# A cross-attention whose heads are weighed with the values as the stationary side

## Chip, cores and metric

The kernel runs on one Trainium2 chip, on 8 cores. Each core computes one of eight sequences by itself; nothing is exchanged. The metric is the device time of one execution, that of the slowest core, in microseconds.

## The reference

A residual stream x of 128 tokens with 128 features passes four gated stages: a cross-attention to a context of 77 tokens (16 heads of 64), six layers of local attention and feed-forward, a second cross-attention to the same context (16 heads of 8), and a mixture of eight experts. The change touches the second cross-attention only:

```python
def _L1_xattn_ref(q, k, v, Wq, bq, Wk, bk, Wv, bv, Wo, bo):
    qh = (q @ Wq + bq).reshape(B, LQ, HEADS, D_K).transpose(0, 2, 1, 3)      # HEADS 16, D_K 8
    kh = (k @ Wk + bk).reshape(B, LKV, HEADS, D_K).transpose(0, 2, 1, 3)     # LKV 77
    vh = (v @ Wv + bv).reshape(B, LKV, HEADS, D_K).transpose(0, 2, 1, 3)
    scores = jnp.einsum('bhqd,bhkd->bhqk', qh, kh) * scale
    attn = jax.nn.softmax(scores, axis=-1)
    out = jnp.einsum('bhqk,bhkd->bhqd', attn, vh)
    concat = out.transpose(0, 2, 1, 3).reshape(B, LQ, D_MODEL)               # D_MODEL 128
    return concat @ Wo + bo

x = x + jnp.tanh(g_xattn[1]) * _L1_xattn_ref(_layernorm(x), ctx_512, ctx_512, ...)
```

## The kernel before

The program is written engine by engine: TensorE, ScalarE, GpSimd, VectorE and the DMA queue of SyncE each have their own instruction stream, and semaphores tie them together. Everything is fp32, apart from the fills named below and the mask of the local layers. The whole kernel is one pass over eight blocks: block 0 is the first cross-attention, blocks 1 to 6 are the local layers, block 7 (`LAST`) is the second cross-attention; then come the experts. Within a block the heads go in eight groups `g` of two heads (`GH` is 2). In what order an engine issues the steps of a block is set by a table of due times (`SECOND_PLAN` for the last block, lines 141 to 153): `due` sorts the steps of each engine by them.

The second attention on the five engines, for each group:

- TensorE `scores` (line 583) makes the scores of two heads, 128 queries by 2 × 77 keys.
- VectorE `minimum` (line 1129) finds the row minima, ScalarE `exponent` (line 878) makes the exponents, one instruction a head.
- TensorE `transpose_probs` (line 600) turns the probabilities, so that keys lie on the partitions, and ScalarE `copy_probs` (line 886) copies them out of PSUM.
- TensorE `weigh_values` (line 623) multiplies: the stationary side is the turned probabilities of a head (77 × 128), the moving side the values of that head with a column of ones beside them (`values_c`, 77 × 9). So each query row gets eight weighed values and its sum.
- VectorE `invert_sums` (line 1139) takes the reciprocal of two sums a row, `divide_heads` (line 1151) multiplies 2 × 8 columns by them and writes them into `heads_c`.

When the last group is divided, TensorE turns `heads_c` (`transpose_heads`, line 636), ScalarE copies it out (`copy_heads`, line 895), and TensorE multiplies it with Wo (`output`, line 644). VectorE adds it to the stream (`gated`, line 1205) and normalises it (`turned_norm`, lines 1040 to 1047, the last of which writes the next tokens `x_t`).

TensorE also runs fills: `keep_warm` (line 477) issues matmuls of 512 bf16 columns whose result nobody reads. How many stand at which place is the table `WARM` (line 56): in the second attention two behind the queries, three ahead of scores 2 (behind the wait for the exponents of group 0), one ahead of the last weighing step, two ahead of the transpose of the heads and two ahead of the output matmul.

The values of the second attention are made in the first local layer, between its other steps: `later_values` (line 1073) on VectorE adds the bias and writes `values_c`. Its column of ones is set by GpSimd at the start of the program (line 991).

Of the kernel before, what the change touches and what calls it, by code (L numbers as in the profile page):

```python
# [28 lines left out]
P = 128  # L29
# [16 lines left out]
VB, VH = 2, 8  # L46
VD = VH * HD
# [8 lines left out]
WARM = {"start": 9, "keys": 8, "queries": 5, "values": 2, "drain": 2, "last_weights": 1, "second_norm": (4, 1, 1, 1),  # L56
        "second_queries": 2, "second_scores": 3, "expert_norm": (4, 1, 1, 2)}
# [52 lines left out]
def evenly(first, later):  # L110
# [39 lines left out]
    "invert_sums": (3353, 4744, 5172, 6542, 6970, 7631, 8329, 8990),  # L150
    "divide_heads": (3566, 4957, 5955, 6755, 7183, 7844, 9070, 9203),
# [65 lines left out]
def build(nc, t, out):  # L217
    ctx = ExitStack()
    with ctx:
# [59 lines left out]
        values_c = sb("values_c", [CTX, H, HC + 1])  # L279
# [15 lines left out]
        heads_c = sb("heads_c", [P, P])  # L295
# [72 lines left out]
        def keys_copy(a, h):  # L368

            r = slice(HD * h, HD * h + HD)  # L370
            return (head_keys_a[r, 4 * a:4 * a + 4, h, :],
                    ps[r, S + a, :].rearrange("p (j c) -> p j c", j=4)[:, :, 0:CTX])

# [63 lines left out]
        def _(pe):  # L437
# [164 lines left out]

            def weigh_values(blk, g):
                n, keys = G * blk + g, KEYS[blk]
                width = (HC if blk == LAST else HD) + 1
                pe.wait_ge(pt_sb, n + 1)
                if 0 < blk < LAST:
                    bank_read(blk, "weigh_values", g)
                elif blk == LAST:
                    if g >= 2:  # L610
                        pe.wait_ge(o_sb, n - 1)
                elif n >= 1:
                    pe.wait_ge(o_sb, n)
                if blk == 0 and g == 0:
                    pe.wait_ge(va_sb, 2)
                    pe.wait_ge(ones_sb, 4)
                elif 0 < blk < LAST:
                    pe.wait_ge(v_sb, VB * (blk - 1) + GH * g // VH + 1)
                elif blk == LAST and g == 0:
                    pe.wait_ge(vc_sb, 1)  # L620
                source = values_a if blk == 0 else values_c if blk == LAST else values
# [5 lines left out]
            def transpose_heads(blk, g):  # L627
                n = G * blk + g
                if blk == LAST and g < G - 1:
                    return  # L630
                pe.wait_ge(o_sb, n + 1)
                if 0 < blk < LAST:
# [3 lines left out]
                pe.transpose(heads_at(blk, g), heads_c[:] if blk == LAST else heads_out[:, n % 2, :], ident)\  # L636
# [22 lines left out]
            def attention(blk):  # L659
# [16 lines left out]
            def feed_forward(l):  # L676
# [34 lines left out]
                if l == 0:  # L711
                    pe.wait_ge(vc_sb, 1)
# [83 lines left out]
        def _(act):  # L796
# [93 lines left out]
            def copy_heads(blk, g):  # L890
                n = G * blk + g
                if blk == LAST:
                    if g == G - 1:
                        act.wait_ge(ht_ps, G * blk + 1)
                        act.activation(heads_t[:, 0, :], heads_at(blk, g), ACT.Copy).then_inc(ht_sb, 1)
# [68 lines left out]
        def _(pool):  # L964
# [26 lines left out]
            pool.memset(values_c[:, :, HC:HC + 1], 1.0).then_inc(ones_sb, 1)  # L991
# [38 lines left out]
        def _(dve):  # L1030
# [39 lines left out]
            def later_values():  # L1070
                dve.wait_ge(vc_ps, 1)
                dve.wait_ge(ones_sb, 4)
                dve.tensor_tensor(values_c[:, :, 0:HC], ps[0:CTX, PT, 0:P].rearrange("p (h d) -> p h d", h=H),
                                  bv_row[0:CTX].rearrange("p (h d) -> p h d", h=H), ALU.add).then_inc(vc_sb, 1)
# [56 lines left out]
            def heads_of(blk, g):  # L1131
                hd = HC if blk == LAST else HD
                return hd, ps[:, bank(blk, "weigh_values", g), 0:GH * (hd + 1)].rearrange("p (h d) -> p h d", h=GH)

            def invert_sums(blk, g):
                n = G * blk + g
                hd, heads = heads_of(blk, g)
                dve.wait_ge(pv_ps, n + 1)
                dve.reciprocal(rsum[:, n % 2].unsqueeze(2), heads[:, :, hd:hd + 1]).then_inc(rs_sb, 1)
# [208 lines left out]
```

## Time and profile before

| what | value |
|---|---|
| median of 3 runs | 244.53 us (244.04 to 245.68) |
| the profiled execution | 244.9 us |
| its span, slowest core (core 3) | 243.0 us |
| spans of the eight cores | 241.7 to 243.0 us |
| TensorE busy, slowest core | 235.0 us (97%) |
| VectorE, ScalarE, GpSimd busy | 149.6, 159.8, 95.4 us |

The span runs from the first to the last instruction of the slowest core in one profiled execution; the execution's own time is longer by what lies around it. In the rows below a number in front is the start in us from the span's start, the next the duration in us. PE is TensorE, PEld its weight loads, DVE VectorE, ACT ScalarE, POOL GpSimd, and L623 is line 623 of the kernel. An fp32 matmul stands in the trace as two records, a transpose as one, so "x8" of a matmul line are four matmuls. A busy TensorE is not one at its peak: the ends of its matmuls are modelled, and a row that merges several records overlaps its neighbours. The granted clock (PEclk, clock) is a share of the upper level.

### The profile page before, as it was taken

Reading aid. Unit: us, or ns where it says so; the run is one execution under the profiler, and the core shown is the slowest. Engines: PE = TensorE matmul, PEld = TensorE weight load, DVE = VectorE, ACT = ScalarE, POOL = GpSimd, SP = SyncE. Lnnn points to the kernel's source line nnn. Section 1 sums busy time; section 2 is a strip of 40 time slices with the busy share of each in tenths; the row PEclk is TensorE's granted clock in tenths of the full one; section 3 lists DMA queues with packets and bytes.
Section 4 is the critical chain, followed back from the end, with each engine's and each line's share of the span. In section 5 each row is a group of like instructions: output and inputs, shape, how many; then the busy total and the mean of one; then the engine's idle time right before and its main releaser. Section 6 shows DMA issues by size and latency. Waiting matters only on the chain.

```text
span 243.0 us, 5324 instructions; the slowest of 8 cores (241.7 to 243.0 us)
## 1 busy us (share of the span) xinstructions
PE 235.0 (97%) x1526; PEld 185.4 (76%) x1526; DVE 149.6 (62%) x515; ACT 159.8 (66%) x543; POOL 95.4 (39%) x118
## 2 busy tenths in 40 slices
PE   7999999999999999999999999999999998999996
PEld 2588566988479876899569985798658975959995
DVE  2044479744996469944897459954798453525342
ACT  2197269955999469975899559985699672822210
POOL 4035069500996039800695009910497000000000
PEclk9999999999999999999999999999999999979999
DMA  6999999999243000700016000420000000000000
GB/s 123 245 276 315 298 394 320 321 341 323 96 144 132 0 3 0 257 5 3 3 29 232 0 0 5 166 93 3 0 4 0 3 0 3 3 0 3 0 3 11
DMA packets 5999, 25.25 MB, mean 104 GB/s; under 512 B 828, under 2 KB 2172, under 8 KB 5330
## 3 DMA queue, kind: packets, MB, share of 16 engines
q1 hardware_dynamic: 5458, 24.29, 31.3%
q10 hardware_dynamic: 512, 0.61, 0.8%
q8 instruction: 13, 0.21, 0.4%
q14 instruction: 16, 0.13, 0.2%
HBM read 24.83 MB, written 0.07 MB: 102 GB/s over the span
## 4 chain that ended last, share of the span: by engine, by line
PE 59%; issue 22%; DVE 9%; POOL 7%; ACT 1%; DVEq 0%; POOLq 0%; ACTq 0%
PE ps L583 8%; PE ps L623 7%; PE ps L477 6%; PE ps L757 6%; PE ps L600 4%; PE ps L552 4%; POOL rnorm L982 4%; PE ps L657 4%; PE ps L528 3%; PE ps L767 3%; POOL rot_cos L975 2%; PE ps L720 2%; DVE rot_sin L1094 2%; PE ps L636 2%; DVE turned L1118 2%
## 5 line engine op out<-in xcount | busy, mean ns | idle before, releaser
L982 POOL TENSOR_TENSOR rnorm<-sumsq,minus_half 128x4 f32<-128x4 f32 x48 | 51.1, 1066 | 32.5 <-DVE sumsq L1101 32.1
L878 ACT ACTIVATE probs<-ps,row_min 128x128 f32<-128x128 f32 (+1 forms) x128 | 37.6, 361 | 1.6 <-DVE row_min L1129 1.3
L967 POOL TENSOR_TENSOR rstd<-moments,minus_half 128x1 f32<-128x1 f32 x10 | 5.6, 556 | 76.7 <-DVE moments L1171 49.0
L1129 DVE TENSOR_REDUCE row_min<-ps 128x2 f32<-128x256 f32 (+1 forms) x64 | 25.1, 393 | 16.4 <-PE ps L583 14.8
L583 PE MATMUL ps<-keys_t,queries_t 128*128 128x256 f32 x96 | 31.0, 405 | 0.0
L975 POOL TENSOR_TENSOR rot_cos<-rot_cos,rot_sin 128x256 f32<-128x256 f32 x42 | 30.3, 726 | 0.0
L528 PE MATMUL ps<-wqkv,x_shift_t 128*128 128x256 f32 x96 | 27.2, 386 | 0.2 <-DVE half_gate L1068 0.2
L868 ACT ACTIVATE keys_t<-ps 64x128 f32<-64x128 f32 x96 | 25.8, 269 | 0.6
L886 ACT ACTIVATE probs_t<-ps 128x256 f32<-128x256 f32 (+1 forms) x64 | 23.2, 383 | 3.9 <-PE ps L600 2.6
L623 PE MATMUL ps<-values,probs_t 128*128 128x65 f32 x192 | 25.7, 267 | 0.0
L623 PEld LDWEIGHTS ps<-values,probs_t 128*128 128x128 f32 x192 | 25.2, 191 | 0.6
L600 PE MATMUL ps<-const,probs 128*128 128x128 f32 (+1 forms) x128 | 25.1, 279 | 0.0
L836 ACT ACTIVATE squares<-ps 128x256 f32<-128x256 f32 x48 | 18.4, 384 | 7.6 <-PE ps L528 7.0
L1101 DVE TENSOR_REDUCE sumsq<-squares 128x4 f32<-128x256 f32 x48 | 19.7, 411 | 5.0 <-ACT squares L836 5.0
L1118 DVE SCALAR_TENSOR_TENSOR turned<-rnorm,rot_cos 128x256 f32<-128x256 f32 x48 | 20.3, 423 | 3.3 <-POOL rnorm L982 3.3
L552 PE MATMUL ps<-const,turned 128*128 128x128 f32 x96 | 19.9, 289 | 2.1 <-DVE turned L1118 1.7
L477 PE MATMUL ps<-warm 128*128 128x512 bf16 x55 | 18.4, 448 | 2.0 <-DVE warm L1265 1.2
L528 PEld LDWEIGHTS ps<-wqkv,x_shift_t 128*128 128x128 f32 x96 | 16.3, 190 | 5.0 <-issue 3.2
L1094 DVE TENSOR_TENSOR rot_sin<-ps,sin_tab 128x256 f32<-128x256 f32 x48 | 19.9, 414 | 0.0
L900 ACT ACTIVATE heads_t<-ps 128x128 f32<-128x128 f32 x56 | 14.3, 281 | 8.5 <-PE ps L636 7.8
L657 PE MATMUL ps<-wo_w,heads_t 128*128 128x128 f32 x96 | 19.8, 294 | 0.0
L1081 DVE TENSOR_TENSOR rot_cos<-ps,cos_tab 128x256 f32<-128x256 f32 x48 | 19.4, 415 | 0.0
(166 smaller groups left out, 448.4 us busy)
## 6 DMA issues: line engine op xcount, KB each, us to landing
wqkv<-in_wqkv SPq DMA_DIRECT2D x5, 1536.0 KB, 27.4
wqkv<-in_experts SPq DMA_DIRECT2D x8, 768.0 KB, 5.4
wo_w<-in_wo_w SPq DMA_DIRECT2D x6, 853.0 KB, 18.1
wqkv<-in_wqkv SPq DMA_DIRECT2D x2, 512.0 KB, 13.3
w_full<-in_w_full SPq DMA_DIRECT2D x6, 128.0 KB, 25.8
row<-in_row SPq DMA_DIRECT2D x1, 578.0 KB, 12.0
wkv_a<-in_wkv_a SPq DMA_DIRECT2D x2, 256.0 KB, 5.2
wqo_a<-in_wqo_a ACTq DMA_DIRECT2D x2, 256.0 KB, 8.9
```

Of the source, the lines that this page charges most:

```text
L477: pe.matmul(ps[:, bank, :], warm16[:, 0:P], warm16[:], start=True, stop=True)
L528: pe.matmul(projected(blk, g), x_shift_t[:], wqkv[:, l % SLOTS, 2 * GD * g:2 * GD * (g + 1)], start=True, stop=True).then_inc(qk_ps, 1)
L552: tr = pe.transpose(ps[:, bank(blk, "transpose_qk", g), j * P:j * P + P], turned[:, m % 2, j * P:j * P + P], ident)
L583: pe.matmul(ps[:, bank(blk, "scores", g), 0:GH * keys], left, right, start=not 0 < blk < LAST, stop=True)\
L600: tr = pe.transpose(ps[0:keys, bank(blk, "transpose_probs", g), h * P:h * P + P], probs[:, n % 2, h, 0:keys], ident)
L623: mm = pe.matmul(ps[:, bank(blk, "weigh_values", g), h * width:(h + 1) * width], probs_t[0:keys, n % 2, h, :], source[0:keys, GH * g + h, ...
L657: pe.matmul(ps[:, Y, 0:P], heads_t[:, n % 2, :], right, start=(g == 0), stop=(g == G - 1)).then_inc(y_ps, 1)
L868: copy = act.activation(keys_t[r, n % 2, h, :], ps[r, bank(blk, "transpose_qk", g), P:2 * P], ACT.Copy)
L878: act.activation(probs[:, n % 2, h, 0:keys], found, ACT.Exp, bias=row_min[:, n % 2, h:h + 1], scale=-1.0).then_inc(p_sb, 1)
L975: pool.tensor_tensor(*sum_of(m), ALU.add).then_inc(ad_sb, 1)
L982: pool.tensor_tensor(rnorm[:, m % 2], sumsq[:, m % 2], minus_half[:], ALU.pow).then_inc(rn_sb, 1)
L1118: dve.scalar_tensor_tensor(turned[:, m % 2].rearrange("p (h d) -> p h d", d=HD), rnorm[:, m % 2].unsqueeze(2).to_broadcast([P, 2 * GH, HD] ...
```

## The change

The sides of the weighing matmul are exchanged. The stationary side is now a block of 128 columns a head (`spread_c`, 77 keys by 16 blocks of 128), all zero but for the head's eight value columns at its own place and eight columns of ones in the other half of the block. The moving side is the turned probabilities of the head, 128 queries. Eight heads add up in one PSUM bank: heads 0 to 7 fill rows 0 to 63 with their weighed values and rows 64 to 127 with their sums, each eight times over; heads 8 to 15, in the other bank, the other way round. So the result stands turned as the output matmul needs it. For each half VectorE takes one reciprocal of 64 × 128 and one product of 64 × 128, which writes straight into `heads_t`. The transpose of the heads and its copy go, and so do the waits of the weighing steps for the divisions. GpSimd sets `spread_c` to zero and its ones at the start; `later_values` writes the values in two pieces. Of the fills, two go ahead of scores 2, the one ahead of the last weighing step, and the two ahead of the transpose.

```diff
-WARM = {"start": 9, "keys": 8, "queries": 5, "values": 2, "drain": 2, "last_weights": 1, "second_norm": (4, 1, 1, 1),
-        "second_queries": 2, "second_scores": 3, "expert_norm": (4, 1, 1, 2)}
+WARM = {"start": 9, "keys": 8, "queries": 5, "values": 2, "drain": 2, "second_norm": (4, 1, 1, 1),
+        "second_queries": 2, "second_scores": 1, "expert_norm": (4, 1, 1, 2)}
...
-    "invert_sums": (3353, 4744, 5172, 6542, 6970, 7631, 8329, 8990),
+    "invert_sums": (5000, 5001, 5002, 6500, 7000, 7001, 7002, 8990),
...
+        def own_columns(half, ones):
+
+            at = half * HALF_H * P + (CD if ones != bool(half) else 0)
+            return spread_c[:, at:at + HALF_H * (P + HC)].rearrange("p (h s) -> p h s", s=P + HC)[:, :, 0:HC]
...
+            def weigh_spread(g):
+
+                n, half = G * LAST + g, GH * g // HALF_H
+                pe.wait_ge(pt_sb, n + 1)
+                if g == 0:
+                    pe.wait_ge(vc_sb, 2)
+                for h in range(GH):
+                    head = GH * g + h
+                    mm = pe.matmul(ps[:, half_bank(half), 0:P], spread_c[:, head * P:(head + 1) * P], probs_t[0:CTX, n % 2, h, :],
+                                   start=(head % HALF_H == 0), stop=(head % HALF_H == HALF_H - 1))
+                mm.then_inc(pv_ps, 1)
...
-                        pe.wait_ge(ht_sb, G * blk + 1)
+                        pe.wait_ge(o_sb, G * blk + 2)
                         pe.matmul(ps[:, Y, 0:P], heads_t[:, 0, :], wo_c, start=True, stop=True).then_inc(y_ps, 1)
...
-                    if not 0 < blk < LAST and g == G - 1 and name in ("weigh_values", "transpose_heads", "output"):
-                        keep_warm("last_weights" if (blk, name) == (LAST, "weigh_values") else "drain", S)
+                    if blk == 0 and g == G - 1 and name in ("weigh_values", "transpose_heads", "output"):
+                        keep_warm("drain", S)
+                    if blk == LAST and (name, g) == ("output", G - 1):
+                        keep_warm("drain", S)
...
-            pool.memset(values_c[:, :, HC:HC + 1], 1.0).then_inc(ones_sb, 1)
+            pool.memset(spread_c[:], 0.0).then_inc(ones_sb, 1)
+            pool.wait_ge(ones_sb, 4)
+            for half in range(2):
+                pool.memset(own_columns(half, True), 1.0).then_inc(ones_sb, 1)
...
-                dve.tensor_tensor(values_c[:, :, 0:HC], ps[0:CTX, PT, 0:P].rearrange("p (h d) -> p h d", h=H),
-                                  bv_row[0:CTX].rearrange("p (h d) -> p h d", h=H), ALU.add).then_inc(vc_sb, 1)
+                found = ps[0:CTX, PT, 0:P].rearrange("p (a h d) -> p a h d", a=2, d=HC)
+                added = bv_row[0:CTX].rearrange("p (a h d) -> p a h d", a=2, d=HC)
+                for half in range(2):
+                    dve.tensor_tensor(own_columns(half, False), found[:, half], added[:, half], ALU.add).then_inc(vc_sb, 1)
...
+            def invert_half_sums(half):
+
+                r, other = (slice(CD * h, CD * h + CD) for h in (half, 1 - half))
+                dve.wait_ge(pv_ps, G * LAST + HALF_H // GH * (half + 1))
+                dve.reciprocal(sums_c[r, :], ps[other, half_bank(half), 0:P]).then_inc(rs_sb, 1)
+
+            def divide_half(half):
+
+                r = slice(CD * half, CD * half + CD)
+                dve.wait_ge(rs_sb, G * LAST + half + 1)
+                dve.tensor_tensor(heads_t[r, 0, :], ps[r, half_bank(half), 0:P], sums_c[r, :], ALU.mult).then_inc(o_sb, 1)
```

The order of TensorE at the end of the second attention, before; L600 is a transpose of probabilities, L623 the weighing, L477 a fill, L636 the transpose of the heads, L644 the output matmul:

```order
L600 MATMUL ps<-const,probs 77x128 x2
L623 MATMUL ps<-values_c,probs_t 128x9 x2
L477 MATMUL ps<-warm 128x512
L623 MATMUL ps<-values_c,probs_t 128x9 x2
L477 MATMUL ps<-warm 128x512 x2
L636 MATMUL ps<-const,heads_c 128x128
L477 MATMUL ps<-warm 128x512 x2
L644 MATMUL ps<-small,heads_t 128x128
L477 MATMUL ps<-warm 128x512 x4
```

And now, from the same transpose on (L610 is that transpose, L621 the weighing, L487 a fill, L664 the output matmul):

```order
L610 MATMUL ps<-const,probs 77x128 x2
L621 MATMUL ps<-probs_t,spread_c 128x128 x4
L487 MATMUL ps<-warm 128x512 x2
L664 MATMUL ps<-small,heads_t 128x128
L487 MATMUL ps<-warm 128x512 x4
```

The last two weighing steps now stand back to back, and one transpose with three fills is gone ahead of the output matmul.

The order of VectorE in the second attention, from the last row minimum (L1129) to the sum with the stream (L1205), before; L1139 is the reciprocal of a group, L1151 its division:

```order
L1129 TENSOR_REDUCE row_min<-ps 128x2
L1139 RECIPROCAL rsum<-ps 128x2
L1151 TENSOR_TENSOR heads_c<-ps,rsum 128x16
L1139 RECIPROCAL rsum<-ps 128x2
L1151 TENSOR_TENSOR heads_c<-ps,rsum 128x16
L1139 RECIPROCAL rsum<-ps 128x2
L1151 TENSOR_TENSOR heads_c<-ps,rsum 128x16
L1139 RECIPROCAL rsum<-ps 128x2 x2
L1151 TENSOR_TENSOR heads_c<-ps,rsum 128x16 x2
L1205 SCALAR_TENSOR_TENSOR resid<-ps,tgate,resid_bias 128x128
```

And now, from the first row minimum (L1153) to the same sum (L1244); L1162 is the reciprocal of a half, L1168 its division:

```order
L1153 TENSOR_REDUCE row_min<-ps 128x2 x8
L1162 RECIPROCAL sums_c<-ps 64x128
L1168 TENSOR_TENSOR heads_t<-ps,sums_c 64x128
L1162 RECIPROCAL sums_c<-ps 64x128
L1168 TENSOR_TENSOR heads_t<-ps,sums_c 64x128
L1244 SCALAR_TENSOR_TENSOR resid<-ps,tgate,resid_bias 128x128
```

All eight row minima now stand ahead of the first reciprocal, and two reciprocals with two products stand where there were eight of each.

## Rows read from the trace of the kernel before

**Rows 1.** The page: busy time, share and instructions; clock in 40 slices.

```profile
PE 235.0 (97%) x1526; PEld 185.4 (76%) x1526; DVE 149.6 (62%) x515; ACT 159.8 (66%) x543; POOL 95.4 (39%) x118
...
PEclk9999999999999999999999999999999999979999
```

**Rows 2.** Span and mean granted clock of two cores.

```profile
core 3: 243.0 us, clock 0.993
...
core 7: 242.5 us, clock 1.000
```

**Rows 3.** Chain of waits, core 7, second attention: start, us, what.

```profile
205.62 0.82 PE ps L477 x3
...
209.86 0.28 PE ps L600 x2
...
210.66 0.22 PE ps L600 x2
210.88 0.80 PE ps L623 x8
...
215.39 0.86 PE ps L477 x4
```

**Rows 4.** Chain of waits, core 3, an expert's second matmul: start, us, what.

```profile
222.55 0.89 PE ps L767 x8
```

**Rows 5.** Timeline, core 7, 212.9 to 217.7 us: start, us, engine, line, operation [idle before].

```profile
212.69 0.38 ACT L886 ACTIVATE probs_t<-ps 77x256 f32<-77x256 f32 x1 [0.28 <-PE ps L600]
...
213.14 0.59 PE L623 MATMUL ps<-values_c,probs_t 77*128 77x9 f32 x4
...
213.77 0.17 DVE L1139 RECIPROCAL rsum<-ps 128x2 f32<-128x2 f32 x1 [0.49 <-PE ps L623]
213.86 0.29 DVE L1151 TENSOR_TENSOR heads_c<-ps,rsum 128x16 f32<-128x16 f32 x2
...
214.57 0.28 ACT L895 ACTIVATE heads_t<-ps 128x128 f32<-128x128 f32 x1 [1.50 <-PE ps L636]
...
214.90 0.49 PE L644 MATMUL ps<-small,heads_t 128*128 128x128 f32 x2
...
217.62 0.29 DVE L1047 TENSOR_TENSOR x_t<-centred_t,ps 128x128 f32<-128x128 f32 x1 [0.38 <-PE ps L451]
```

**Rows 6.** Lines 1139 and 1151: ns min/median/max, first and last start, form.

```profile
L1139 DVE RECIPROCAL rsum<-ps x64: 150/170/172, 16.1 to 213.0; 128x2 f32<-128x2 f32 x64
...
L1151 DVE TENSOR_TENSOR heads_out<-ps,rsum x56: 279/291/293, 16.3 to 192.6; 128x128 f32<-128x128 f32 x56
L1151 DVE TENSOR_TENSOR heads_c<-ps,rsum x8: 154/174/175, 207.5 to 213.2; 128x16 f32<-128x16 f32 x8
```

**Rows 7.** Windows, core 3: length, PE, PEld, DVE, ACT, POOL busy, PEclk, DMA.

```profile
213.00:214.00 1.00, 0.97 (x5) 0.26 (x3) 0.37 (x3) 0.21 (x1) 0.00 (x0) 0.83 0.00 0
214.00:215.00 1.00, 1.00 (x5) 0.77 (x4) 0.00 (x0) 0.98 (x2) 0.00 (x0) 0.50 0.00 0
215.00:216.00 1.00, 1.00 (x4) 0.30 (x2) 0.84 (x3) 0.57 (x2) 0.00 (x0) 0.50 0.00 0
216.00:217.00 1.00, 1.00 (x5) 0.77 (x4) 0.00 (x0) 0.00 (x0) 0.55 (x1) 0.50 0.00 0
217.00:218.00 1.00, 1.00 (x8) 0.90 (x7) 0.29 (x1) 0.00 (x0) 0.00 (x0) 0.96 0.00 0
```

**Rows 8.** Timeline, core 3: last weighing step and the next tokens.

```profile
212.35 0.60 PE L623 MATMUL ps<-values_c,probs_t 77*128 77x9 f32 x4
...
218.15 0.29 DVE L1047 TENSOR_TENSOR x_t<-centred_t,ps 128x128 f32<-128x128 f32 x1 [0.21 <-PE ps L451]
```

**Rows 9.** Timeline, core 3, GpSimd at the start of the program.

```profile
0.72 1.12 POOL L984 MEMSET head_keys_a<- 128x1232 f32 x1 [0.29 <-POOLq L1337]
...
16.04 1.00 POOL L1000 TENSOR_TENSOR cos_tab<-row,const 128x384 f32<-128x384 f32 x1 [10.77 <-DMA const<-in_const]
```

**Rows 10.** Timeline, core 3, VectorE in the first feed-forward layer.

```profile
54.24 0.23 DVE L1073 TENSOR_TENSOR values_c<-ps,row 77x128 f32<-77x128 f32 x1
55.53 0.35 DVE L1177 TENSOR_SCALAR centred_t<-ps,small 128x128 f32<-128x128 f32 x1 [1.05 <-PE ps L707]
```

More of the change, by code:

```diff
@@ L46 @@
 VB, VH = 2, 8
+HALF_H = H // 2
 VD = VH * HD
@@ L615, in weigh_values @@
                     pe.wait_ge(va_sb, 2)
-                    pe.wait_ge(ones_sb, 4)
-                elif 0 < blk < LAST:
+                    pe.wait_ge(ones_sb, 3)
+                elif 0 < blk:
                     pe.wait_ge(v_sb, VB * (blk - 1) + GH * g // VH + 1)
-                elif blk == LAST and g == 0:
-                    pe.wait_ge(vc_sb, 1)
-                source = values_a if blk == 0 else values_c if blk == LAST else values
+                source = values_a if blk == 0 else values
                 for h in range(GH):
@@ L628, in transpose_heads @@
                 n = G * blk + g
-                if blk == LAST and g < G - 1:
+                if blk == LAST:
                     return
                 pe.wait_ge(o_sb, n + 1)
-                if 0 < blk < LAST:
+                if 0 < blk:
                     bank_read(blk, "transpose_heads", g)
@@ L635, in transpose_heads @@
                     pe.wait_ge(ht_sb, n)
-                pe.transpose(heads_at(blk, g), heads_c[:] if blk == LAST else heads_out[:, n % 2, :], ident)\
+                pe.transpose(heads_at(blk, g), heads_out[:, n % 2, :], ident)\
                     .then_inc(ht_ps, 1)
@@ L1135, in invert_sums @@
+            def divide_half(half):
+                r = slice(CD * half, CD * half + CD)
+                dve.wait_ge(rs_sb, G * LAST + half + 1)
+                dve.tensor_tensor(heads_t[r, 0, :], ps[r, half_bank(half), 0:P], sums_c[r, :], ALU.mult).then_inc(o_sb, 1)
             def invert_sums(blk, g):
+                if blk == LAST:
+                    if g % (G // 2) == G // 2 - 1:
+                        invert_half_sums(g // (G // 2))
+                    return
                 n = G * blk + g
-                hd, heads = heads_of(blk, g)
+                heads = heads_of(blk, g)
@@ L1138, in invert_sums @@
                 dve.wait_ge(pv_ps, n + 1)
-                dve.reciprocal(rsum[:, n % 2].unsqueeze(2), heads[:, :, hd:hd + 1]).then_inc(rs_sb, 1)
+                dve.reciprocal(rsum[:, n % 2].unsqueeze(2), heads[:, :, HD:HD + 1]).then_inc(rs_sb, 1)
             def divide_heads(blk, g):
+                if blk == LAST:
+                    if g % (G // 2) == G // 2 - 1:
+                        divide_half(g // (G // 2))
+                    return
                 n = G * blk + g
-                hd, heads = heads_of(blk, g)
+                heads = heads_of(blk, g)
@@ L1144, in divide_heads @@
                 dve.wait_ge(rs_sb, n + 1)
-                if blk == LAST:
-                    dst = heads_c[:, GH * HC * g:GH * HC * (g + 1)]
-                else:
-                    dst = heads_out[:, n % 2]
-                    if n >= 2:
-                        dve.wait_ge(ht_ps, n - 1)
-                dve.tensor_tensor(dst.rearrange("p (h d) -> p h d", h=GH), heads[:, :, 0:hd],
-                                  rsum[:, n % 2].unsqueeze(2).to_broadcast([P, GH, hd]), ALU.mult).then_inc(o_sb, 1)
+                if n >= 2:
+                    dve.wait_ge(ht_ps, n - 1)
@@ L1154, in attention @@
+                dve.tensor_tensor(heads_out[:, n % 2].rearrange("p (h d) -> p h d", h=GH), heads[:, :, 0:HD],
+                                  rsum[:, n % 2].unsqueeze(2).to_broadcast([P, GH, HD]), ALU.mult).then_inc(o_sb, 1)
             def attention(blk):
```

28 lines of the change are left out of this document (13 added, 15 removed).

## Prediction

> **What bounds the kernel now.** I read the page first. TensorE is busy for 97% of the span and the granted clock is at its upper level nearly everywhere, with one dip in the slice that holds the end of the second attention [rows 1]. Then I read the clock of each core, and here one view decides the rest: core 3 is the slowest with 243.0 us and a mean clock of 0.993, core 7 has 242.5 us at a clock of 1.000 [rows 2]. So two things set the end: the work of the stage, and on which cores the clock falls in it. I take the stage from core 7, where nothing disturbs it, and price the dip on core 3 apart.
>
> In the chain of waits of core 7 the second attention runs from 205.62 to 213 us on TensorE alone [rows 3]: three fills, then scores, transposes and weighing in turn. The reader is to see two lengths there. Four weighing matmuls (eight records, nine columns each) take 0.80 us, 0.20 each. A pair of transposes takes 0.28 us where it stands behind a weighing step, and 0.22 us elsewhere. From the last weighing step on, the timeline shows a relay between engines [rows 5]: TensorE 213.14 to 213.73, reciprocal and division on VectorE to 214.15, a transpose on TensorE, a copy on ScalarE (214.57 to 214.85), and the output matmul from 214.90. From the end of the last weighing step to the start of the output matmul that is 214.90 − 213.73 = 1.17 us.
>
> The profiled execution took 244.9 us with a span of 243.0, so 1.9 us lie around the span. It stands 0.4 us above the median of the runs shown, 244.53. I make the sum against 243.0 and carry the difference over to the median.
>
> **The change part by part.**
>
> *Fills.* Three fills stand between the wait for the first exponents and scores 2, so they are paid in full. Four fills take 0.86 us in the chain of core 7 [rows 3], 0.215 each; two fewer give −0.43 us. The one fill ahead of the last weighing step ends before ScalarE's copy of the last probabilities (212.69 to 213.07) lets that step start at 213.14 [rows 5]; the two behind the transpose lie beside ScalarE's copy of the heads. They go at nothing.
>
> *Weighing.* There are sixteen matmuls as before, now with 128 columns moving instead of 9. An fp32 matmul with 128 by 128 is in the trace: eight records, so four matmuls, take 0.89 us [rows 4], 0.2225 each. That is only 0.023 us above the 0.20 of nine columns. Of the sixteen, twelve lie on the path (the first pair waits for a copy, the last pair is costed below): +0.28 us. What may be given back is the 0.06 us by which three transposes are longer behind a weighing step [rows 3]: −0.18. I take +0.10, with ends at −0.18 (no matmul dearer) and +0.28 (nothing given back).
>
> Here the skill speaks against the change. The Trainium skill, TensorE: Matmul & The Clock Gate, section "Back-to-back issue gap", counts a matmul by its moving columns; by its figure of N/2.4 ns, 119 more columns in two records each of twelve matmuls would be some 1.2 us instead of my 0.28 (an estimate from that page), and the sum would end 0.9 us higher. The trace does not agree for nine columns: they cost 0.20 us and not a fourteenth of 0.2225.
>
> *Last weighing step.* It ends in 0.59 us with nine columns. A matmul of two records with 128 columns takes 0.49 us from start to end (the output matmul, [rows 5]) and two more records add 0.22: 0.71, so +0.11 us.
>
> *The relay.* The transpose, the copy and two handovers go; the output matmul now waits for VectorE alone. What stays is the handover to VectorE (0.04 us, 213.73 to 213.77), the reciprocal R, a handover of 0.04, a product of 128 columns (0.291 us, [rows 6]) and 0.06 to TensorE: R + 0.43. The trace has no reciprocal of 128 columns; it has 64 of two columns, with a median of 0.170 us [rows 6]. The products give the fixed part: 0.291 at 128 columns and 0.174 at 16 make 1.045 ns a column, so 0.157 without columns. Two columns of a reciprocal cost 0.170 − 0.157 = 0.013 us more than nothing, 6.4 ns each, six times a product's column. Lower end: that is a fixed addition and a column costs what a product's does, R = 0.17 + 126 × 0.00105 = 0.30. Upper end: the fixed part is the shortest of the 64, 0.150, 10 ns a column, R = 0.15 + 128 × 0.010 = 1.43. I take the row of the operation itself, R = 0.157 + 128 × 0.0064 = 0.98. The relay is then 1.41 us against 1.17: +0.24; at the ends −0.44 and +0.69.
>
> The Trainium skill, VectorE: DVE Perf Modes, section "First, the fixed hardware budget", says that Reciprocal runs an iterative divide with a repeat count of 8. If that means eight cycles a column at the page's 0.96 GHz, R would be about 1.22 us (an estimate from that page) and the sum 0.24 us higher; whether it does, two columns can't settle.
>
> *Covered edits.* The reciprocal and division of the first half run on VectorE behind the last row minimum while TensorE weighs the second half; behind them in VectorE's queue stand only those of the second half, and no one else waits. Of the sixteen small VectorE operations that go, all but the last pair lie beside TensorE's work. ScalarE loses one copy and starts its table load earlier, which nobody waits for. GpSimd gains a memset of 2176 columns at the start: 1232 columns take 1.12 us, so 2176 about 2.0, and some 0.3 for two of 64 columns; it idles 10.77 us there [rows 9], and without that cover it would be 2.3 us. The values are written in two pieces instead of one of 0.23 us, beside a wait of 1.05 us before VectorE's next operation [rows 10].
>
> *Sum of the stage:* −0.43 + 0.10 + 0.11 + 0.24 = +0.02 us, between −0.43 − 0.18 + 0.11 − 0.44 = −0.94 and −0.43 + 0.28 + 0.11 + 0.69 = +0.65.
>
> *The clock.* On core 3 it falls within the slice from 213 to 214 us to the lower of its two levels, 1.2 GHz, and is back just past 217; over these slices 0.17 + 3 × 0.50 + 0.04 = 1.71 us of full clock are lost [rows 7]. From the start of the last weighing step to the start of the operation that writes the next tokens, core 3 takes 218.15 − 212.35 = 5.80 us, core 7 217.62 − 213.14 = 4.48 [rows 5, 8]: the dip costs 1.32. Ahead of it, weighing moved nine columns a record in the same time in which it now moves 128. I take it that the dip goes. Then core 3 would end at 243.0 − 1.32 = 241.7 and core 7 is the slowest: 242.5 + 0.02 = 242.5, that is 0.5 us under 243.0. The profiled execution would take 244.4, and the median 244.0.
>
> **The rivals.**
>
> *The reciprocal is cheap.* R = 0.30 makes the stage 0.68 us shorter than forecast: 243.3. For it speaks that 13 ns above a fixed part are little to build on; against it, that a product of sixteen columns takes 0.174 us, hardly more than this reciprocal of two [rows 6].
>
> *The reciprocal is dear.* R = 1.43 makes it 0.45 longer: 244.5. The page named above speaks for this side.
>
> *The clock falls on a late core.* This one ends slower. Five fills go, and TensorE now waits 1.41 us for VectorE with 0.43 us of fills. If the clock falls there on core 7, which leads with 242.5, its 1.32 us come on top: 242.5 + 1.32 = 243.8, so 245.3. It decides from the moment when it is core 7 and not core 3; core 3 alone could fall and end with 243.0. Against it stands the denser weighing just ahead. The Trainium skill, TensorE: Matmul & The Clock Gate, section "What's actually happening", has it that the throttled state is the default and that activity lifts it, which bears on a longer wait with fewer fills; the dip on core 3 agrees in kind.
>
> *It falls already behind scores 2*, where two fills went. In a stretch that is TensorE's alone, a fall like that of core 3 costs all of its 1.71 us [rows 7]: 244.0 + 1.7 = 245.7, and with a dear reciprocal 246.2. For it speaks that TensorE waits there already; against it, that core 7 holds its clock there with nine columns a record, and core 3 too: 1.71 of 243.0 us is the whole of its 0.993 [rows 2].
>
> *The dip stays as it is, on the early cores alone.* Then the change moves nothing that can be seen: 243.0 + 0.02, so 244.5.
>
> **How the numbers follow.** Forecast 0.32, cheap reciprocal 0.20, late core 0.22, dear reciprocal 0.13, early dip unchanged 0.08, fall behind scores 2 0.05. The range reaches from the cheap reciprocal less the 0.5 us by which the lowest run lies under the median, 242.8, to the fall behind scores 2 with 0.2 more, 245.9. The runs shown spread from 244.04 to 245.68, so 1%, 2.4 us, is about what a measurement of this kernel can tell from no change. Faster by more than that (under 242.1) needs the cheap reciprocal and more: 0.06. Slower (over 247.0) needs two falls of the clock: 0.05. The rest, 0.89, is within.
>
> **What would show it.** Right: one fill of 0.22 us ahead of scores 2; weighing matmuls near 0.22 us each; a reciprocal of 64 by 128 near 1 us; the output matmul some 1.4 us behind the end of the last weighing step; a clock of 1.000 on all cores from 205 to 217. Wrong: a reciprocal at 0.3 or 1.4, weighing matmuls far above 0.23, a clock of 0.5 in the attention, or a longer start because of the memset.

## The result, and the profile after

The forecast was 244.0 us. Four executions of the changed kernel gave a median of 250.25 us (246.92 to 254.63) beside 245.11 of the kernel before; the ratio is 1.0158, with a 95% interval of 1.011 to 1.0206. Timed again with eleven executions (the fifth experiment), it gave 247.01 us, ratio 1.0076, 1.0042 to 1.0111. Six of these eleven lie between 246.55 and 247.01 us and five at 250 or more; of the kernel before, timed beside them, six of 31 lie at 249 or more. The ratios leave out executions over 1.5% above the fastest of their kernel, but two near 250 us stay in each of them, and without these the second is about 1.005. So the change is slower, by some 1.3 us in the usual execution and by more in the others, and 244.0 was wrong. The profiled execution took 254.63 us, with a span of 252.7 us on core 6; I read it on cores 3 and 7 first, and on core 6 behind them.

The second attention is not where the time went. The page's busy row answers to [rows 1], the spans to [rows 2]:

```profile
PE 241.9 (96%) x1517; PEld 189.0 (75%) x1520; DVE 151.3 (60%) x504; ACT 160.1 (63%) x542; POOL 97.6 (39%) x120
```

```profile
core 3: 244.6 us, clock 1.000
...
core 7: 244.6 us, clock 1.000
```

The chain of waits of core 7 (start, us, what) answers to [rows 3]:

```profile
207.71 0.39 PE ps L487
...
210.51 0.22 PE ps L610 x2
210.73 0.89 PE ps L621 x8
211.62 0.22 PE ps L610 x2
```

One fill of 0.39 us stands where three took 0.82, so the two fills gave −0.43 us. Four weighing matmuls take 0.89 us instead of 0.80, and the transposes behind them are back at 0.22. From the last copy of probabilities on, the timeline of core 7 answers to [rows 5, 6]:

```profile
214.53 0.38 ACT L908 ACTIVATE probs_t<-ps 77x256 f32<-77x256 f32 x1 [0.32 <-PE ps L610]
...
215.72 0.95 DVE L1162 RECIPROCAL sums_c<-ps 64x128 f32<-64x128 f32 x1 [1.37 <-PE ps L621]
...
216.70 0.29 DVE L1168 TENSOR_TENSOR heads_t<-ps,sums_c 64x128 f32<-64x128 f32 x1
217.05 0.49 PE L664 MATMUL ps<-small,heads_t 128*128 128x128 f32 x2 [0.94 <-DVE heads_t L1168]
...
219.76 0.29 DVE L1069 TENSOR_TENSOR x_t<-centred_t,ps 128x128 f32<-128x128 f32 x1 [0.37 <-PE ps L461]
```

From that copy to the reciprocal: 215.72 − 214.53 = 1.19 us against 213.77 − 212.69 = 1.08, the +0.11 of the last weighing step. The reciprocal takes 0.95 us where 0.98 was forecast. From its start to the output matmul it is 217.05 − 215.72 = 1.33 us against 214.90 − 213.77 = 1.13, so +0.20 instead of +0.24. From the first fill to the next tokens, core 7 takes 219.76 − 207.71 = 12.05 us against 217.62 − 205.62 = 12.00: +0.05 where the sum said +0.02. The windows of core 3, two microseconds later than [rows 7], show no dip any more, and the four fills behind its output matmul take 1.03 us (1.91 before), as on all eight cores:

```profile
214.00:215.00 1.00, 1.00 (x9) 0.81 (x8) 0.28 (x1) 0.66 (x3) 0.00 (x0) 1.00 0.02 8
...
216.00:217.00 1.00, 0.06 (x2) 0.02 (x1) 0.89 (x2) 0.35 (x2) 0.00 (x0) 1.00 0.00 0
217.00:218.00 1.00, 1.00 (x6) 0.64 (x7) 0.46 (x2) 0.00 (x0) 0.00 (x0) 1.00 0.00 0
```

But the stage begins at 207.71 and not at 205.62. Of these 2.09 us, 1.98 are lost in the first 10 us of the program. Its start on core 7, timeline of the changed kernel:

```profile
4.19 1.99 DVE L1058 TENSOR_SCALAR normed<-resid,moments,rstd 128x128 f32<-128x128 f32 x1 [0.74 <-POOL rstd L986]
4.19 1.91 POOL L1010 MEMSET spread_c<- 77x2176 f32 x1
6.16 0.23 POOL L1013 MEMSET spread_c<- 77x64 f32 x2
...
6.33 0.45 PE L450 MATMUL ps<-const,normed 128*128 128x128 f32 x1 [1.13 <-DVE normed L1058]
...
6.57 3.48 PE L487 MATMUL ps<-warm 128*128 128x512 bf16 x8
...
9.98 2.01 PE L473 MATMUL ps<-ctx_t,wkv_a 64*128 64x77 f32 x16
```

and the same start in the kernel before:

```profile
4.51 0.45 DVE L1036 TENSOR_SCALAR normed<-resid,moments,rstd 128x128 f32<-128x128 f32 x1 [0.73 <-POOL rstd L967]
4.51 0.12 POOL L991 MEMSET values_c<- 77x16 f32 x1
...
5.10 0.41 PE L440 MATMUL ps<-const,normed 128*128 128x128 f32 x1
...
5.34 1.90 PE L477 MATMUL ps<-warm 128*128 128x512 bf16 x8
...
8.00 2.01 PE L463 MATMUL ps<-ctx_t,wkv_a 64*128 64x77 f32 x16 [0.76 <-DMA ctx_t<-in_ctx_t]
```

The reader is to see four things. GpSimd's zeros cost 1.91 us, near the 2.0 forecast. VectorE's first normalisation begins at the same moment and takes 1.99 us instead of 0.45, on all eight cores. TensorE, whose nine fills end at 5.2 us, waits 1.13 us for it. And the eight fills queued behind the token transpose take 3.48 us instead of 1.90, so that the keys begin at 9.98 us, behind the fills and not, as before, behind the landing of a DMA. In the eight cores' timelines the keys begin between 6.89 and 8.00 us before, and between 8.26 and 10.65 after; five of the eight cores have the slow fills (3.21 to 3.62 us), three keep 1.89. Before, three cores took 2.15 to 2.79 us there and the others 1.9. The length of TensorE's wait alone does not decide it: core 1 waits 1.86 us and keeps 1.89, core 3 waits 0.94 us and takes 3.62. Why one core is caught and another not stays open.

On core 6 it lasts longest. Its fills, and its key matmuls, which took 2.01 us on core 7:

```profile
7.10 3.62 PE L487 MATMUL ps<-warm 128*128 128x512 bf16 x8
...
10.65 3.69 PE L473 MATMUL ps<-ctx_t,wkv_a 64*128 64x77 f32 x16
```

Up to about 27 us its matmuls take up to twice as long as core 7's. In the chains of waits its first sum with the stream starts at 38.31 us and core 7's at 30.20; the 8.1 us between them are also what parts the two spans, 252.7 and 244.6. So the longest span, too, is made at the start.

### The profile page after: what moved, and what is told of

Read it like the earlier page. It is cut to its first block, busy times and chain, and to the rows that moved or that the text cites. A ratio compares the mean times of both kernels' runs of the same rounds, so it can differ in the third digit from the quotient of the medians.

```text
span 252.7 us, 5293 instructions; the slowest of 8 cores (242.9 to 252.7 us)
## 1 busy us (share of the span) xinstructions
PE 241.9 (96%) x1517; PEld 189.0 (75%) x1520; DVE 151.3 (60%) x504; ACT 160.1 (63%) x542; POOL 97.6 (39%) x120
## 4 chain that ended last, share of the span: by engine, by line
PE 49%; issue 28%; DVE 11%; POOL 9%; DMA 1%; ACT 0%; DVEq 0%; POOLq 0%
PE ps L593 6%; PE ps L779 6%; POOL rnorm L1001 5%; PE ps L487 4%; PE ps L643 4%; PE ps L610 3%; PE ps L562 3%; PE ps L789 3%; POOL rot_cos L994 3%; PE ps L538 3%; PE ps L677 2%; DVE rot_sin L1118 2%; DVE turned L1142 2%; PE ps L621 2%; PE ps L548 2%
## 5 line engine op out<-in xcount | busy, mean ns | idle before, releaser
L1153 DVE TENSOR_REDUCE row_min<-ps 128x2 f32<-128x256 f32 (+1 forms) x64 | 25.0, 393 | 24.0 <-PE ps L593 22.4
L610 PE MATMUL ps<-const,probs 128*128 128x128 f32 (+1 forms) x128 | 25.2, 280 | 0.0
L487 PE MATMUL ps<-warm 128*128 128x512 bf16 x47 | 18.3, 508 | 2.1 <-DVE warm L1304 1.2
```

Of the source, the lines that this page charges most:

```text
L487: pe.matmul(ps[:, bank, :], warm16[:, 0:P], warm16[:], start=True, stop=True)
L610: tr = pe.transpose(ps[0:keys, bank(blk, "transpose_probs", g), h * P:h * P + P], probs[:, n % 2, h, 0:keys], ident)
L1153: dve.tensor_reduce(row_min[:, n % 2], found, AX.X, ALU.min).then_inc(mn_sb, 1)
```

## The experiments

Theory A: the zeros on GpSimd hold the normalisation, and TensorE's clock is then late (A2) or not (A1). Theory B: the start is late for another reason, or the attention costs more than its timeline shows. In the table, "norm." is the duration of the first normalisation and "keys" the span of starts of the keys over the eight cores, both from each profiled execution. Ratios are to the kernel before on the same chip.

| run | median us | ratio, 95% interval | norm. us | keys from us |
|---|---|---|---|---|
| e1 zeros behind the tables | 244.82 | 0.9978, 0.9957 to 0.9999 | 0.40 | 7.16 to 8.17 |
| e2 before, with zeros | 246.97 | 1.0049, 1.0025 to 1.0072 | 1.99 | 8.10 to 10.07 |
| e3 zeros behind the normalisation | 245.17 | 0.9987, 0.9969 to 1.0005 | 0.34 | 6.93 to 8.13 |
| e4 twelve fills | 245.52 | 1.0003, 0.9985 to 1.0020 | 1.99 | 8.06 to 9.47 |
| e5 changed kernel again | 247.01 | 1.0076, 1.0042 to 1.0111 | 1.99 | 8.12 to 10.78 |
| e6 e1 with three fills | 245.60 | 1.0008, 0.9987 to 1.0029 | | |
| e7 e1, reciprocals twice | 246.74 | 1.0047, 1.0026 to 1.0068 | | |
| e8 zeros in eight pieces | 244.91 | 0.9976, 0.9957 to 0.9996 | 0.40 | 6.75 to 7.71 |
| e9 normalisation of two tensors | 244.41 (one) | | 0.35 | 6.83 to 7.88 |
| e10 zeros ahead of the power | 246.39 (one) | | 0.65 | 7.98 to 9.81 |
| e11 zeros in two pieces | 246.48 | 1.0037, 1.0009 to 1.0066 | 1.08 | 7.25 to 9.73 |
| e12 e9, timed | 246.56 | 1.0000, 0.9953 to 1.0046 | 0.35 | 6.52 to 7.79 |

**e1: the zeros elsewhere.**

```diff
-            pool.memset(spread_c[:], 0.0).then_inc(ones_sb, 1)
...
+            pool.memset(spread_c[:], 0.0).then_inc(ones_sb, 1)
             norm_scale(LN_L)
```

> The zeros and ones of spread_c are written behind the cosine and sine tables (about 21 to 24 us, where GpSimd has nothing to do) and not beside the first normalisation; all the rest is as in the changed kernel. Theory A (GpSimd's fill of 2176 columns holds VectorE's first normalisation, and TensorE's start with it): the normalisation takes 0.45 us or less again, the token transpose starts near 4.8 to 5.3, the keys start at 7 to 8 us on all cores, and the time is 243.5 to 244.8, a ratio of 0.995 to 1.000 to the kernel before. Rival B (the start is late for another reason, such as a transfer that lands later, or the second attention is what costs): no change against the changed kernel, 247 to 250, ratio 1.010 to 1.020. Rival C (GpSimd is only late later: the zeros now stand ahead of its power for the second normalisation at 28.5 us): 244.5 to 246.

0.9978: theory A, and the rest of the change is worth about its forecast −0.5 us (0.0022 of 245.7, with an interval from 0 to 1.1). B falls, and so does C: on core 3 GpSimd has been idle for 4.77 us when that power starts at 29.09. The timeline of core 3 shows the same zeros at 22 us beside other instructions of VectorE:

```profile
22.13 1.90 POOL L1028 MEMSET spread_c<- 77x2176 f32 x1
22.25 0.17 DVE L1178 RECIPROCAL rsum<-ps 128x2 f32<-128x2 f32 x1 [0.39 <-PE ps L643]
22.45 0.29 DVE L1190 TENSOR_TENSOR heads_out<-ps,rsum 128x128 f32<-128x128 f32 x1
```

They take the 0.170 and 0.291 of [rows 6]. So GpSimd does not hold whatever VectorE does.

**e2: the zeros alone.** One line more in the kernel before, of a tile that nobody reads:

```diff
+            pool.memset(spread_c[:], 0.0)
             pool.memset(values_c[:, :, HC:HC + 1], 1.0).then_inc(ones_sb, 1)
```

> The kernel before with one instruction more: the same fill of 77 rows by 2176 columns on GpSimd at the place where the changed kernel has it, of a tile that nobody reads. Theory A: the normalisation takes about 2.0 us, the keys start 1 to 3 us later than 6.9 to 8.0, and the whole loss of the changed kernel comes back: 246.5 to 251 us, ratio 1.008 to 1.022. Rival B: 244.0 to 245.5, ratio 1.000 within 0.004.

1.0049, with the normalisation at 1.99 us on all cores: one instruction on an idle engine, whose result is not used, makes the kernel before slower. The ratio is below the 1.008 to 1.022 expected, and its interval reaches B's 1.004; what decides against B is the normalisation itself and the keys, which start 1.2 to 2.1 us later than 6.89 to 8.00. On core 5 the recorded clock shows what follows. Its windows (length, then busy PE, PEld, DVE, ACT, POOL, then granted clock):

```profile
5.00:6.00 1.00, 0.00 (x0) 0.00 (x0) 1.00 (x1) 0.00 (x0) 1.00 (x1) 1.00 0.89 209
6.00:7.00 1.00, 0.10 (x1) 0.13 (x2) 0.85 (x3) 0.00 (x0) 1.00 (x3) 1.00 0.97 203
7.00:8.00 1.00, 1.00 (x6) 0.43 (x7) 0.13 (x1) 0.28 (x1) 0.23 (x1) 0.90 1.12 258
8.00:9.00 1.00, 1.00 (x4) 0.43 (x3) 0.00 (x0) 0.00 (x0) 0.00 (x0) 0.50 0.90 268
```

TensorE does next to nothing from 5 to 7 us, and behind that the granted clock falls to 0.50, the lower level, 1.2 GHz. The fills take 0.43 us each there. The trace of the changed kernel has no record of the granted clock in its first microseconds, so there I read the level from the fills: 0.43 us each is the lower, 0.22 the upper one. On its five slow cores the nine fills ahead of the wait took 4.02 us, nearly all at the lower level, and the token transpose took 0.45 us: there the clock did not fall behind the wait, it came up late.

**e3: GpSimd waits for the normalisation.**

```diff
+            pool.wait_ge(ln_out, LN_A + 1)
             pool.memset(spread_c[:], 0.0).then_inc(ones_sb, 1)
```

> The changed kernel, with GpSimd waiting for the end of the first normalisation before it writes the zeros, which then run from about 5 to 7 us. Theory A: only the meeting of the two counts, so the normalisation takes 0.35 to 0.45, the keys start at 7 to 8 us, and the time is 243.5 to 245.5. Rival D (GpSimd's 2 us at the start delay something else, as minus_ident behind them, or hold VectorE's next instructions too): 246 to 250, with the normalisation short all the same.

The normalisation takes 0.34 us, the least of all, and the ratio is 0.9987: only the meeting counts. Rival D falls.

**e4: twelve fills.**

```diff
-WARM = {"start": 9,
+WARM = {"start": 12,
```

> The changed kernel with 12 fills at TensorE's start where it has 9, so that TensorE stands idle for 0.3 us or less ahead of the token transpose and not for 0.9 to 1.9. The normalisation takes 2.0 us as in the changed kernel. Theory A2 (the hold costs its 1.5 us, and the rest of the loss is the clock, which stays at the lower level because TensorE stood idle): the fills behind the token transpose take 0.22 us and not 0.43, the keys start at 8.3 to 8.8 us on all cores, and the time is 245 to 246, ratio 1.002 to 1.006. Rival A1 (the hold alone, whatever the clock): no change, 247 to 250.

The normalisation stays at 1.99 us, but the fills behind the token transpose take 1.89 us on seven cores and 2.19 on one. The timeline of core 7:

```profile
4.63 1.99 DVE L1058 TENSOR_SCALAR normed<-resid,moments,rstd 128x128 f32<-128x128 f32 x1 [0.73 <-POOL rstd L986]
...
6.76 0.30 PE L450 MATMUL ps<-const,normed 128*128 128x128 f32 x1 [0.66 <-DVE normed L1058]
6.90 1.89 PE L487 MATMUL ps<-warm 128*128 128x512 bf16 x8
8.72 2.01 PE L473 MATMUL ps<-ctx_t,wkv_a 64*128 64x77 f32 x16
```

Its ratio of 1.0003 is a little under the 1.002 to 1.006 of A2, and far from A1. The hold alone costs 0.0025 of 245.7 against e1, about 0.6 us (the intervals allow 0 to 1.3); the clock that stays low is the larger part. TensorE still waits 0.66 us on this core, so the idle time is shorter, not gone as I had put it, and two other cores wait 1.16 and 1.32 us and keep 1.89 too. With three fills more the clock is up when the wait ends: the transpose takes 0.30 us on the seven cores.

**e5: the changed kernel again.**

> The changed kernel once more, with more repetitions and beside the kernel before on one chip. Two theories of the size of its loss. Theory A2: the hold of the normalisation costs all cores 1 to 1.5 us, and TensorE's clock then stays at its lower level on some of the cores, which costs 1.5 more there and on a rare core 6 to 8; the slowest core sets the time, so it is 246.5 to 247.2 in most executions and 250 to 255 where one core is caught for long, with a ratio of 1.004 to 1.008 of the undisturbed ones, near that of the kernel before with the zeros added (1.0049). Rival E: the changed kernel loses more than the zeros alone explain, by something in its later stages: nearly all executions at 249 to 251, ratio 1.012 to 1.020.

247.01 us and 1.0076: A2's size, and E's 1.012 to 1.020 is out, though the first four executions had given 1.0158. Between this and e1 lie 0.0098 of 245.7, 2.4 us, which the start alone takes (1.8 us by the six executions that lie together). Whether the changed kernel loses a little more than e2's zeros and e1's gain together (1.0049 − 0.0022 = 1.0027) the intervals leave open.

**e6: three fills again, on top of e1.**

```diff
-        "second_queries": 2, "second_scores": 1,
+        "second_queries": 2, "second_scores": 3,
```

> The changed kernel with its zeros behind the tables (as in the first experiment) and with three fills ahead of the third scores of the second attention, as the kernel before has them, where the change leaves one. By the prediction's step the two fills cost 0.43 us on the path, so 0.43 us longer than the first experiment: ratio near 0.9995 where that had 0.9978. Rival F (the scores wait for something else there and the fills lie in that wait): no difference, 0.9978 within 0.0015. Rival G (without the fills the clock falls in the second attention of some cores, and they give it back): shorter than the first experiment by 0.3 us or more.

1.0008 against 0.9978, so 0.7 us longer, with an interval from about 0 to 1.5 that holds 0.43. G falls. The time alone does not exclude F, whose limit was 0.0015; against F stands the chain of waits, in which three fills take 0.82 us on the path and one 0.39. Here and in e1 no core shows a mean clock of 0.990 to 0.997, which 76 of 272 (34 executions of the kernel before by 8 cores) do beside e1: so it is not the two fills that keep the dip away.

**e7: each reciprocal twice, on top of e1.**

```diff
+                dve.reciprocal(spare[r, :], ps[other, half_bank(half), 0:P])
                 dve.reciprocal(sums_c[r, :], ps[other, half_bank(half), 0:P]).then_inc(rs_sb, 1)
```

> The changed kernel with its zeros behind the tables, and each half's reciprocal of 64 rows by 128 columns computed twice, the first time into a tile that nobody reads. By the prediction's step the last half's reciprocal stands wholly on the path from the last weighing to the division: 0.96 us longer than the first experiment, 245.7 to 246.0, ratio 1.0015 to 1.002, and the first half's lies beside other work and costs nothing. Rival H (part of it is hidden, as the reciprocal's end is not what the output waits for): 0 to 0.5 us longer. Rival I (the first half's is on the path too, as VectorE gets to its next instructions late): 1.9 us longer.

1.0047, so 0.0069 of 245.7 or 1.7 us longer than e1: more than the 0.96 expected, and by its size rival I. The timelines say otherwise. On core 2 the first half's extra reciprocal delays nothing, and the second half's adds 0.8 us (each of the two takes 0.88 to the next start when they follow each other). On core 1 the clock falls as well:

```profile
216.00:218.00 2.00, 2.00 (x7) 1.02 (x7) 0.84 (x3) 0.00 (x0) 0.54 (x1) 0.50 0.00 0
```

From the output matmul to the next tokens core 1 takes 219.95 − 215.72 = 4.23 us, and 217.02 − 214.31 = 2.71 in e1. 15 of 72 core records (9 executions) have a mean clock of 0.990 to 0.997, and none of 104 in e1. So the reciprocal does stand on the path, and what exceeds it is a dip of the clock behind a wait of TensorE that has grown from 0.94 to 1.75 us. That is the third rival of the prediction, brought about.

**e8 and e11: the zeros in pieces.**

```diff
-            pool.memset(spread_c[:], 0.0).then_inc(ones_sb, 1)
+            for k in range(8):
+                pool.memset(spread_c[:, 272 * k:272 * k + 272], 0.0).then_inc(ones_sb, 1)
```

> The changed kernel with the zeros at their old place beside the first normalisation, but written in eight pieces of 272 columns and not in one of 2176. Theory J (an instruction of VectorE that meets one of GpSimd waits for the end of that one instruction): the normalisation gets in behind one or two pieces and takes 0.5 to 0.9 us, the keys start 0 to 0.5 us later than in the kernel before, 244.5 to 245.7. Rival K (the two share a way into SBUF all along, with GpSimd ahead): the normalisation still ends with the last of the zeros and takes 2.0 us, 246.5 or more.

> The changed kernel with the zeros at their place in two pieces of 1088 columns. Theory J (VectorE waits for the end of the one instruction of GpSimd it meets): the normalisation takes about 1.0 to 1.1 us (0.96 of one piece and a little), between the 0.40 of eight pieces and the 1.99 of one; the token transpose starts 0.2 to 0.6 later than in the kernel before, and the time is 245.0 to 246.2. Rival O (two pieces hold it as one does, since GpSimd starts the second before VectorE gets in): 2.0 us, 246.5 or more.

The timelines of core 7, eight pieces first, then two:

```profile
4.55 0.40 DVE L1059 TENSOR_SCALAR normed<-resid,moments,rstd 128x128 f32<-128x128 f32 x1 [0.73 <-POOL rstd L986]
4.55 2.26 POOL L1011 MEMSET spread_c<- 77x272 f32 x8
```

```profile
4.73 1.08 DVE L1059 TENSOR_SCALAR normed<-resid,moments,rstd 128x128 f32<-128x128 f32 x1 [0.73 <-POOL rstd L986]
4.73 2.02 POOL L1011 MEMSET spread_c<- 77x1088 f32 x2
```

0.40, 1.08 and 1.99 us for pieces of 272, 1088 and 2176 columns: the normalisation waits for the end of the one piece that it meets, and then gets in. (It ends about 0.1 us behind that piece, sooner than its own 0.34 us would have it; that stays open.) Theory J holds, K and O fall. The 0.40 is less than expected, no more than in e1 beside fills of 16 columns. The two pieces come out slower than expected, as one core (keys at 9.73 us) has the slow fills in the profiled execution. The eight pieces cost GpSimd 0.35 us more than one, and give the program 0.0100 of 245.8, 2.5 us, against e5.

**e9 and e12: another form of the normalisation, beside the zeros in one piece.**

```diff
-dve.tensor_scalar(dst[:], src[:], moments[:, 0:1], rstd[:], ALU.subtract, ALU.mult)
+dve.scalar_tensor_tensor(dst[:], src[:], moments[:, 0:1], rstd[:].to_broadcast([P, P]), ALU.subtract, ALU.mult)
```

> The changed kernel, zeros in one piece at their place, with the first normalisation written as an instruction of three operands (the residual, the mean, and the power broadcast along its row as a second tensor), which computes the same. The zeros do not hold VectorE's reciprocals, products and minima that read PSUM (first experiment, at 21 to 24 us). Theory L (an instruction of VectorE is held when it takes both of its ways into SBUF, be it for one tensor in two halves or for two tensors): still held, about 2.0 us. Rival M (only one that streams one tensor through both ways is held): it takes 0.25 to 0.4 us beside the zeros, the token transpose starts near 5.0, and the time is that of the first experiment.

> The kernel of the ninth experiment (zeros in one piece at their place, the first normalisation with two tensors) timed against the kernel before. If the hold of the normalisation is all that the changed kernel loses, this is the change with its loss taken away: the ratio of the first and eighth experiments again, 0.9976 within 0.002, with the normalisation at 0.35 us on all cores. If the zeros beside it still cost something that one look does not show (the ways into SBUF that other instructions of VectorE need, or the start of minus_ident 2 us later): 1.000 or more.

The timeline of e9 on core 7:

```profile
4.17 0.35 DVE L1058 SCALAR_TENSOR_TENSOR normed<-resid,moments,rstd 128x128 f32<-128x128 f32 x1 [0.73 <-POOL rstd L986]
4.17 1.91 POOL L1010 MEMSET spread_c<- 77x2176 f32 x1
```

Rival M, against what I had expected: with a second tensor the normalisation is not held at all. The Trainium skill, GPSIMD Engine Reference, section "1. Specifications", says that GpSimd's interfaces to SBUF are shared with VectorE, with contention for VectorE's instructions in a two-port mode or with two SBUF inputs; VectorE: DVE Perf Modes, section "Mode 2×_2P — use both read ports for one tensor", puts an instruction of one SBUF tensor into such a mode. The runs agree for the one tensor (1.99 against 0.34 us) and differ for two (0.35 us beside the zeros). But the second tensor here is a column broadcast, and the zeros only write SBUF; two full tensors, or a GpSimd instruction that reads SBUF, were not tried. That a shared interface is what holds the normalisation is the Trainium skill's account; the runs show that the fill holds it, until when, and that it goes by the instruction's form. The timing of e12 is inconclusive: its interval of 0.9953 to 1.0046 holds both answers.

**e10: the zeros earlier**, ahead of the first power, so that they meet the statistics (core 3):

```diff
+            pool.memset(spread_c[:], 0.0).then_inc(ones_sb, 1)
...
             norm_scale(LN_A)
```

> The changed kernel with the zeros written ahead of the first normalisation's power, from 2.3 us on, so that they meet VectorE's statistics of the residual (one tensor read from SBUF, six numbers per row written) and not its normalisation. Theory L: the statistics read one tensor in one way and are not held: 0.29 us as before; the power comes behind the zeros, at 4.2 to 4.5 us on the cores whose residual lands early, so the normalisation starts 0.7 late there and takes 0.35 to 0.45. Rival N (GpSimd's zeros hold every instruction of VectorE that reads SBUF): the statistics take up to 1.7 us.

```profile
2.41 1.91 POOL L1007 MEMSET spread_c<- 77x2176 f32 x1
2.84 0.29 DVE L1054 BATCH_NORM_STATS2 stats<-resid 128x6 f32<-128x128 f32 x1 [1.69 <-DMA resid<-in_x]
...
5.23 0.65 DVE L1058 TENSOR_SCALAR normed<-resid,moments,rstd 128x128 f32<-128x128 f32 x1 [1.86 <-POOL rstd L986]
5.26 0.53 POOL L1016 TENSOR_SCALAR minus_ident<-const 128x128 f32<-128x128 f32 x1
```

The statistics read SBUF and are not held; N falls. The power comes at 4.64 us, behind the ones too, so the normalisation starts later than expected. It takes 0.65 us beside minus_ident, which e1, with the same instructions as close together, does not show; that stays open.

## Why the prediction was wrong

*Covered edits* is the step that failed. It counted the zeros' 2 us as hidden because GpSimd "idles 10.77 us there" [rows 9]. The duration was right and the idle time is there, but the cover was looked for on the engine that writes the zeros, and not on the one that they hold. The runs put in its place: the zeros start at the same moment as VectorE's normalisation and hold it until they end (e2, e3, e8, e11), 1.5 us; TensorE, idle for 1 to 2 us more, goes on at the lower clock on some cores (e4); and behind the token transpose stand eight fills, which at that clock take 1.3 to 1.7 us more. The step's own fallback, "without that cover it would be 2.3 us", comes near the 2.4 us between e1 and e5 by luck: it counted the fill on the path, and the path holds 1.5 us of it and the late clock. No rival had its place at the start of the program; of what would show it wrong, "a longer start because of the memset" was named and given no chance, and the 0.05 for a time over 247.0 rested on two falls of the clock.

*Fills*: −0.43 forecast, −0.43 in the chain, 0.7 with a wide interval in e6. *Weighing*: 0.89 us for four matmuls as forecast, and the transposes gave back their 0.06; ahead of the last copy the stage gained 0.25 us (7.07 against 6.82, from the first fill to that copy) where −0.43 + 0.10 was forecast, so the weighing cost 0.18 there and not 0.10. *Last weighing step*: +0.11, as forecast. What the Trainium skill's TensorE: Matmul & The Clock Gate, section "Back-to-back issue gap", would have made of the weighing by the prediction's estimate, a sum 0.9 us higher, did not show: the stage came out 0.03 us above the sum. *Relay*: R is 0.95 us, against 0.98 taken and bounds of 0.30 and 1.43; the relay costs +0.20 instead of +0.24. That 13 ns above a fixed part carried a figure so close is partly luck. The rivals of a cheap and of a dear reciprocal fall with it, and so does the 1.22 us estimated from the Trainium skill, VectorE: DVE Perf Modes, section "First, the fixed hardware budget". The values written in two pieces take 0.29 us instead of 0.23 and lie beside VectorE's wait, as said.

*The clock*: the dip of core 3 is gone in the changed kernel, and no core record of e1 lies between 0.990 and 0.997. That with the stage's sum is what the forecast of −0.5 us was made of, and e1, which leaves the start as it was, gives 0.0022 of 245.7, 0.5 us, with an interval from 0 to 1.1. Why the dip goes was argued with denser weighing; that is not shown, so this part may have come true by luck. Neither rival of a fall in the attention came in the changed kernel, but e7 shows that 0.8 us more of waiting would have brought the first one.

What comes out ahead of both kernels, by some 0.5 us, is the change with its zeros behind the tables (e1), or in eight pieces (e8): 0.9978 and 0.9976, each with an interval that ends just under 1.

## What to carry to other kernels

An instruction on an idle engine is covered only if the other engines' instructions beside it were looked at too: which of them it holds, and what is queued behind that one. A long fill of zeros belongs beside instructions that it does not hold, or is cut into pieces, since the other engine gets in between. Here a hold of 1.5 us at the start of the program cost cores 7 and 3 some 2.0 and 2.6 us at their keys, and core 6 another 8, as TensorE's clock came up late behind it.

## What the runs showed of the hardware

- A TENSOR_SCALAR of 128 by 128 fp32 from SBUF to SBUF takes 0.34 us alone on VectorE, 0.40 beside short GpSimd fills, 1.08 beside one of 1088 columns and 1.99 beside one of 2176. A SCALAR_TENSOR_TENSOR of the same size takes 0.35 beside the longest, its second tensor a broadcast column; BATCH_NORM_STATS2 from SBUF (0.29), RECIPROCAL (0.17) and TENSOR_TENSOR (0.29) from PSUM aren't held either.
- A RECIPROCAL of 64 by 128 fp32 takes 0.95 us, of 128 by 2 0.17: by these two points a column costs about 6.2 ns (0.78 us for 126), where a product's column costs 1.05.
- Behind a wait of TensorE of 0.94 us in the second attention no core record of e1 shows the dip (0 of 104); behind one of 1.75 us 15 of 72 do.
- Behind a wait of TensorE of 0.9 to 1.9 us at the program's start, eight fills of 512 columns take 3.21 to 3.62 us on five cores and 1.89 on three; on one core the lower level lasts to about 27 us and costs 8.1 us. With three fills more ahead of the wait, seven cores take 1.89 and one 2.19.
